# Halves of a sample group overlapped by one turn in a four-layer preact network, and layer 0's transfers moved from SyncE to GpSimd

## The chip, the cores and the metric

The kernel runs on one core of a Trainium2 chip. The metric is device time in microseconds (us) of one execution. The core has TensorE (PE in the profile) for matmuls, VectorE (DVE) and ScalarE (ACT) for elementwise work and copies out of PSUM, GpSimd (POOL), and SyncE (SP), which here only issues DMAs. Each engine works through its own instructions strictly in order, and they meet at semaphores. All data here is float32.

## The reference

The input x is (512, 16, 64, 64). Four residual layers follow each other; each adds a function of the group-normalised input (8 groups of two channels, over both channels and the 64 x 64 pixels, so each sample's statistics are its own).

```python
x = x + _L0_conv_ref(_gn(x), ...)   # a spatial transformer
x = x + _L1_conv_ref(_gn(x), ...)   # 3x3 complex convolution of the spectrum
x = x + _L2_conv_ref(_gn(x), K)     # 3x3 convolution, last row and column masked
x = x + _L3_conv_ref(_gn(x))        # gates between two halves of the channels
```

Layer 0 treats each of the 16 channels as a frame. It correlates the frame with a 28 x 28 template, takes a softmax over the 37 x 37 result, and two hidden layers and a tanh give a position z_where. At that position a 28 x 28 digit is resampled from the frame with a cubic kernel, 16 digits go through two hidden layers (400 and 200 wide) and are summed to z_what, a decoder (200, 400, 784, sigmoid) makes one digit of it, and this is resampled back into each frame at its z_where:

```python
x = softmax(fc, -1)
x = relu(x @ where_w1 + where_b1)
x = relu((x @ where_w2 + where_b2).reshape(b, t, 2, 100))
z_where = tanh(x[..., 0, :] @ where_wloc + where_bloc)
digits = vmap(vmap(lambda f, w: _st(f, w, DIGIT)))(frames, z_where)
x = relu(digits.reshape(b, t, -1) @ what_w1 + what_b1)
...
digit_recon = sigmoid((x @ dec_w3 + dec_b3).reshape(b, DIGIT, DIGIT))
frames_recon = vmap(lambda d, ws: vmap(lambda w: _st(d, w, fs))(ws))(digit_recon, z_where)
```

Layer 1 takes the real FFT of each channel, convolves real and imaginary part over the frequencies and channels with complex 3 x 3 weights (zeros beyond the edges of the spectrum), adds a bias, and transforms back. Layer 3 gates u (channels 0 to 7) by the sign of its product with v's sum over the rows, and v by u's:

```python
left_gate = relu(sign(einsum('bkmd,bkd->bkm', u, v.sum(axis=2))))[..., None]
right_gate = relu(sign(einsum('bknd,bkd->bkn', v, u.sum(axis=2))))[..., None]
return concatenate([left_gate * u, right_gate * v], axis=1)
```

## The kernel before, in words

The 512 samples go in 64 groups of 8. A group's frames lie in `raw`, its layer 0 result in `x1`, both 128 partitions x 4096 elements. Layers 1 to 3 work on halves of 4 samples; a half is the view `half(i, ...)` of `x1`, which each layer updates in place. The outer loop is over groups g; in its body each engine runs a function `turn(g, a)` with a = g + 1: layers 1, 2 and 3 of the two halves t = 2g and 2g + 1 of group g, one half after the other, and between them, as a hand-written list, the steps of layer 0 of group a (names that begin with `layer0_`). Layer 0 of group 0 stands ahead of the loop and the last group has a turn without layer 0. The order of every engine is what its own `turn` says.

Of a half, layer 1 is: group norm (`half_norm1`, statistics across partitions by a matmul with `ones`, `half_stats(t, 1)`), a DFT along one axis as 5 matmuls (`half_freq`), its copies out of PSUM into `work`, a trip to DRAM that turns the layout and pads it (`half_windows` stores `zs`, `half_windows_back` loads it), the mixing of frequencies and channels as 70 matmuls of 64 x 68 (`half_mix`), its copies into `fcb`, a second trip (`half_mixed`, `ys`, back into `work`), two small matmuls for a correction of the edges and the inverse DFT (`half_inverse`), whose result DVE adds to the half. Layer 2 is a norm, a trip (`half_columns`, `xs`), 18 matmuls (`half_conv2`), a trip back (`half_back`, `y2s`), and an add with a mask (L991). Layer 3 is a norm, sums over rows and products on DVE (`half_layer3`, `half_gate`), a matmul that sums over partitions, the gated add, transposes back to the input's layout (`half_turn`) and the store to `out` (`half_out`). One set of buffers serves all three layers, the wide `work` and the small `bsmall`, and PSUM banks 4 to 7 serve the halves' matmuls; layer 0 has banks 0 to 3.

Layer 0 of group a is in the even turn (i = 0): load of the 16 pieces of x_dram (`layer0_load`, L320) once x1 of the group before is done, squares on ACT and sums on DVE, normalised frames into `cut`, two DMAs of `cut` onto itself (`layer0_copies`, L326 and L327) so that the two halves of the partitions hold neighbouring rows, the template correlation as 60 matmuls in four pieces (`layer0_conv`, L1076) with copies into `fcb`, softmax and the first where matmuls. In the odd turn (i = 1): the rest of where, the cubic profiles and their norms (`layer0_profiles`, `layer0_norms`), their trips through DRAM (`pt` and `pd` for profiles, `rnt` and `rnd` for norms), the resampling of digits by 128 small matmuls a pass (`layer0_cut`, L1139, and `layer0_digits`), the what layers, the decoder (`layer0_dec_out`, L1198), the digit's trip (`ds`), and the pasting back (`layer0_aa` L1209, `layer0_x_turned`, `layer0_x1`). `layer0_rec` (L367) loads `pd` as 1024 rows of 64 elements in each of 8 DMAs, and `layer0_rec_norms` (L375) loads `rnd`.

All these DMAs are issued by SP, in the order of its `turn`. A wait there holds everything behind it. GpSimd has one instruction a group, the multiplication at L496 of `frm` by a part of `cut`, and issues no DMA in the loop.

## Time and profile before

The median of 3 runs is 21920.51 us, from 21915.61 to 21940.25.

| | |
|---|---|
| profiled execution, its own time | 21914.4 us |
| its span in the trace | 21912.6 us |
| PE busy (matmuls) | 12807.0 us, 58% |
| DVE busy | 9587.5 us, 44% |
| ACT busy | 6091.1 us, 28% |
| POOL busy | 358.0 us, 2% |
| period of one group | 337.2 us |

The busy shares are averages over the whole span, and since every group does the same, over each group too. No engine is busy for more than 58% of the time, so the rows to read are those that say in which order things wait for each other: the chain of waits, which goes back from the last instruction through what released each one, and the timelines, in which the idle time before an instruction stands in brackets with what ended it. A line such as L501 or L1139 can be a helper through which many steps go; the tile names tell them apart.

### The profile page before, as it was taken

What the parts mean: (1) busy time and instruction counts of PE and PEld (TensorE: products, weight loads), DVE (VectorE), ACT (ScalarE), POOL (GpSimd) and SP (SyncE); (2) the same over time, 40 slices, a digit from 0 to 9 for tenths busy, and PEclk for the clock granted to TensorE, in tenths of its full rate; (3) what the DMA queues carried; (4) which work ended last, traced back from release to release, by engine and by line L of the source; (5) the groups of instructions that cost most, each with busy time, mean ns of one, the idle gap of its engine ahead of it and who ended that gap; (6) DMA issues with size and microseconds to landing.
All of it is one profiled execution on the core that took longest, in us unless ns stands there. A gap on an engine that the chain in (4) does not pass through costs nothing.

```text
span 21912.6 us, 261312 instructions
## 1 busy us (share of the span) xinstructions
PE 12807.0 (58%) x105344; PEld 8069.7 (37%) x105344; DVE 9587.5 (44%) x11034; ACT 6091.1 (28%) x12350; POOL 358.0 (2%) x73
## 2 busy tenths in 40 slices
PE   4565566555655665556656655566556555665564
PEld 2333333333333333333333333333333333333332
DVE  3444444444344444444444444444444444444443
ACT  1222222322222223222222222222322222223222
POOL 0000000000000000000000000000000000000000
PEclk8777777777777777777777777777777777777776
DMA  3444545444445454454454444544544445444443
GB/s 75 105 103 95 109 95 108 100 102 105 101 97 107 97 108 99 101 106 99 99 108 97 104 101 97 111 97 100 106 100 104 101 97 111 97 100 105 101 104 82
DMA packets 2526010, 2208.87 MB, mean 101 GB/s; under 512 B 1262273, under 2 KB 2409040, under 8 KB 2426296
## 3 DMA queue, kind: packets, MB, share of 16 engines
q1 hardware_dynamic: 2525070, 2193.59, 46.8%
q8 instruction: 927, 15.19, 0.3%
q14 instruction: 13, 0.10, 0.0%
HBM read 1335.69 MB, written 719.30 MB: 94 GB/s over the span
## 4 chain that ended last, share of the span: by engine, by line
DMA 32%; PE 32%; DVE 18%; issue 6%; ACT 6%; SPq 5%; ACTq 0%; DVEq 0%
DMA work<-zs 9%; DMA ys<-fcb 6%; DMA work<-y2s 4%; DVE work L944 4%; DMA work<-ys 4%; PE PS L1274 4%; DMA y2s<-work 3%; PE PS L1255 3%; ACT cut L501 3%; DVE work L943 3%; PE PS L1303 3%; PE PS L1305 3%; PE PS L1304 3%; PE PS L1313 3%; PE PS L1289 3%
## 5 line engine op out<-in xcount | busy, mean ns | idle before, releaser
L1076 PE MATMUL PS<-cut,t_toep 128*111 128x416 f32 x7680 | 3002.7, 549 | 705.8 <-DMA cut<-cut 705.8
L1076 PEld LDWEIGHTS PS<-cut,t_toep 128*111 128x111 f32 x7680 | 1374.0, 181 | 2221.8 <-issue 1501.5
L978 DVE TENSOR_TENSOR x<-x,PS 128x256 f32<-128x256 f32 x1024 | 385.8, 419 | 3324.6 <-PE PS L1291 3324.6
L501 ACT ACTIVATE work<-PS 96x504 f32<-96x504 f32 (+4 forms) x1920 | 1009.7, 555 | 2798.3 <-PE PS L1305 1894.1
L1274 PE MATMUL PS<-work,mix_w 128*64 128x68 f32 x16384 | 783.2, 271 | 1402.2 <-DMA work<-zs 1402.2
L1255 PE MATMUL PS<-work,t_dft 128*128 128x469 f32 (+1 forms) x1280 | 759.0, 759 | 1237.5 <-DVE work L963 1237.5
L991 DVE SCALAR_TENSOR_TENSOR x<-work,t_live,x 128x2048 f32<-128x2048 f32 x128 | 301.0, 2351 | 2529.4 <-DMA work<-y2s 2529.4
L501 ACT ACTIVATE cut<-PS 32x112 f32<-32x112 f32 (+1 forms) x2560 | 986.8, 385 | 1048.0 <-PE PS L1139 980.2
L1274 PEld LDWEIGHTS PS<-work,mix_w 128*64 128x64 f32 x16384 | 740.2, 182 | 1438.9 <-issue 1356.5
L501 ACT ACTIVATE fcb<-PS 128x476 f32<-128x476 f32 (+2 forms) x896 | 604.9, 675 | 2366.4 <-PE PS L1274 1795.8
L615 ACT ACTIVATE work<-x,bsmall 128x64 f32<-128x64 f32 x3072 | 1066.7, 446 | 248.8 <-DVE bsmall L936 248.8
L944 DVE TENSOR_TENSOR work<-work,bsmall 128x1536 f32<-128x1536 f32 x384 | 1083.0, 2820 | 13.3
L602 ACT ACTIVATE work<-x 128x2048 f32<-128x2048 f32 x256 | 489.2, 1911 | 1651.1 <-DVE x L991 1349.5
L1139 PE MATMUL PS<-cut,frm 64*64 64x28 f32 x16384 | 610.7, 237 | 570.8 <-DMA cut<-pt 559.7
L1255 PEld LDWEIGHTS PS<-work,t_dft 128*128 128x128 f32 x1280 | 342.4, 280 | 1617.6 <-DVE work L963 1255.0
L1167 PE MATMUL PS<-cut,t_what_w 128*100 128x128 f32 x3584 | 566.3, 336 | 609.8 <-DVE cut L896 609.8
L891 DVE TENSOR_TENSOR cut<-cut,small 128x896 f32<-128x896 f32 x64 | 69.9, 1093 | 1841.5 <-DMA small<-rnt 1841.5
L923 DVE TENSOR_REDUCE bsmall<-work 128x32 f32<-128x2048 f32 x384 | 875.2, 2279 | 0.0
L943 DVE TENSOR_TENSOR work<-x,bsmall 128x1536 f32<-128x1536 f32 x384 | 817.4, 2129 | 10.9
L1139 PEld LDWEIGHTS PS<-cut,frm 64*64 64x64 f32 x16384 | 596.6, 158 | 591.1 <-issue 586.6
L1303 PE MATMUL PS<-work,t_l_taps 128*96 128x512 f32 (+1 forms) x1536 | 737.6, 562 | 124.2 <-DMA work<-xs 124.2
L1313 PE MATMUL PS<-work,t_halves 128*128 128x512 f32 x1024 | 610.5, 751 | 302.7 <-DVE work L1001 301.1
(165 smaller groups left out, 20018.8 us busy)
## 6 DMA issues: line engine op xcount, KB each, us to landing
work<-zs SPq DMA_DIRECT2D x256, 1139.0 KB, 12.4
work<-xs SPq DMA_DIRECT2D x128, 1408.0 KB, 6.9
ys<-fcb SPq DMA_DIRECT2D x256, 578.0 KB, 7.9
cut<-cut SPq DMA_DIRECT2D x128, 1056.0 KB, 9.5
y2s<-work SPq DMA_DIRECT2D x128, 1056.0 KB, 5.6
raw<-x_dram SPq DMA_DIRECT2D x1024, 128.0 KB, 2.8
frm<-pd SPq DMA_DIRECT2D x512, 256.0 KB, 7.6
cut<-rnd SPq DMA_DIRECT2D x512, 256.0 KB, 9.9
```

Of the source, the lines that this page charges most:

```text
L501: return nc.scalar.activation(o, i, ACT.Copy)
L615: ins = nc.scalar.activation(view(work, XNB + frames * p + (1 if step > 1 else N) * s_, (step, 64)), half(i, 512 * p + 64 * s_, (1, 64)), ...
L923: nc.vector.tensor_reduce(view(bsmall, BST + pairs, (1, pairs)), view(work, SQ, (64, pairs), (1, 64)), AX, ALU.add).then_inc(on["b_sums"], 1)
L943: blink(nc.vector.tensor_tensor(dst, source, wide(BRS), ALU.mult), t)
L944: nc.vector.tensor_tensor(dst, dst, wide(BNM), ALU.add).then_inc(on["b_xn_ready"], 1)
L1076: ins = mm(bank(j, 0, CM, 0, (XS, 32), (1, XS)), view(tab["toep"], CM * e, (1, CM)), view(cut, 1 + FS * 32 * j + XP * (PAIRED[e] % 3) + PA ...
L1139: ins = mm(bank(2 * (t4 % 2) + u, 64 * u, 64 * u + 64, 28 * j, (1, D)), rows(frm, 64 * u, 64 * u + 64, 64 * (8 * s_ + 4 * q2 + r), (1, 64) ...
L1255: mm(bank(4 + k % 4, 0, 128, 0, (1, w)), tab["dft"][:, :], view(work, XNB + 7 * NA * k, (1, w)), start=True, stop=True).then_inc(on["dft"], 1)
L1274: ins = mm(o, l, row(r_), start=j == 0 and m == 0, stop=m == len(terms) - 1 and n1 > 0, skip_group_check=True)
L1289: mm(bank(4 + k, 0, 128, 256 * j, (1, 256)), tab["idft"][:, :], view(work, YK + 2 * SH * NH * (2 * k + j), (NH, 2 * SH), (1, 32)), start=j ...
L1303: mm(bank(b, 0, 96, 0, (1, N * m)), tap(1), view(work, v, (1, N * m)), start=True, stop=False, skip_group_check=True)
L1313: mm(bank(4 + k, 0, 128, 0, (1, 512)), tab["halves"][:, :], view(work, PRODS + 512 * k, (1, 512)), start=True, stop=True).then_inc(on["gat ...
```

## The change

The samples, groups, matmul forms and the arithmetic stay, but for the few forms named below. What changes is which halves stand beside each other, who has which buffer, and who issues what.

*Two streams.* `turn` now takes a group, a half i and two flags. It runs layer 1 of half u = 2g + i (functions `first_...`) and layers 2 and 3 of the half before it, t = u - 1 (functions `second_...`), interleaved by hand with the steps of layer 0 of group a = g + 1. The loop body is an even and an odd turn; ahead of it stand a turn with layer 1 only and one with both, behind it two turns without layer 0 and one with layers 2 and 3 only. Layer 1 has buffers `wa` and `asmall`, layers 2 and 3 have `work`, `bsmall` and, for the statistics of layer 2, `msmall`. Layer 1's matmuls use PSUM banks 4 and 5, those of layers 2 and 3 banks 6 and 7, so each PE step waits for a copy from its third bank on, where it had waited from its fifth. `x1` has three places for halves instead of two: layer 0 writes places 0 and 1, `first_inverse` reads place i and writes its sum to place 2i, and the layers behind work there (`slot`).

*Buffers.* `where_w1` and `dec_w3`, which had stood in SBUF each for itself, share `wbig` and are reloaded in each group (`layer0_where_w` from a DRAM copy `ww` made at the start, `layer0_dec_w` from the input). `cut` is smaller; the correlation's result goes from `fcb` into `cut`, the norms' rows and the digits share a place that `layer0_cut` has read before (hence the added wait for `o1` in `layer0_norms_back`), and RBY shares the place of AA.

*Layer 0's transfers.* The functions `layer0_load` to `layer0_digit` of SP's program stand in GpSimd's now, in the order of its own `turn_even` and `turn_odd`, with L496's multiplication as `layer0_wrx` (L515). `layer0_copies` makes four DMAs of a quarter each instead of two of a half, each as soon as its quarter is normalised. SP keeps the halves' DMAs and the output.

*Order.* The steps of layer 0 stand at other places. `layer0_conv(a, 2)`, `(a, 3)`, the softmax and the where matmuls are in the odd turn; `layer0_what` to `layer0_x1(a, 0)` stand at the odd turn's end, behind both streams. On ACT `second_squares` (L720) stands ahead of `first_mix`'s copies. On DVE the product with two tables in layer 1's norm is two instructions instead of one. The correction of layer 1's edges is one matmul from a gathered copy of two columns instead of two.

```diff
@@ PE @@
-            def turn(g, a):
-                for i in range(2):
-                    t = g * 2 + i if isinstance(g, int) else pe.snap(g * 2 + i)
-                    first, second = a is not None and i == 0, a is not None and i == 1
-                    if i == 0:
-                        layer0_x_turned(g, 1)
...
+            def turn(g, a, i, ahead, behind):
+                u = g * 2 + i if isinstance(g, int) else pe.snap(g * 2 + i)
+                t = u - 1 if isinstance(g, int) else pe.snap(g * 2 + i - 1)
+                slot = 2 * (1 - i)
+                first, second = a is not None and i == 0, a is not None and i == 1
+                if behind:
+                    second_stats(t, 2)
+                if ahead and i == 0:
+                    layer0_x_turned(g, 1)
+                    layer0_x1(g, 1)
+                if second:
+                    layer0_conv(a, 2)
+                if ahead:
+                    first_stats(u)
+                if second:
+                    layer0_conv(a, 3)
+                if ahead:
+                    first_freq(u)
+                if first:
+                    layer0_stats(a)
+                if second:
+                    layer0_max(a)
+                    layer0_spread(a)
+                if behind:
+                    second_conv2(t)
+                if second:
+                    layer0_where(a)
+                    layer0_where_rest(a)
+                    layer0_where_deep(a)
+                if ahead:
+                    first_mix(u)
+                if behind:
+                    second_stats(t, 3)
+                if first:
+                    layer0_conv(a, 0)
+                if second:
+                    layer0_profiles(a)
+                    layer0_norms(a)
+                if ahead:
+                    first_inverse(u)
+                if second:
+                    layer0_cut(a, 0, 4)
+                if behind:
+                    second_gate(t)
+                if first:
+                    layer0_conv(a, 1)
+                if second:
+                    layer0_digits(a, 0)
+                    layer0_digits(a, 2)
+                if behind:
+                    second_turn(t, slot)
+                if second:
+                    layer0_what(a)
+                    layer0_what_deep(a)
+                    layer0_dec(a)
+                    layer0_dec_out(a)
+                    layer0_aa(a)
+                    layer0_x_turned(a, 0)
+                    layer0_x1(a, 0)
@@ DVE @@
...
+                if behind:
+                    second_norm(t, slot, 2)
+                if ahead:
+                    first_norm(u, i)
+                if first:
+                    layer0_norm(a)
+                    layer0_copies(a, 0)
+                    layer0_copies(a, 1)
+                if second:
+                    layer0_max(a)
+                    layer0_diag(a)
+                    layer0_shift(a)
+                if behind:
+                    second_edge(t)
+                if second:
+                    layer0_where(a)
+                if behind:
+                    second_layer3(t, slot)
+                if second:
+                    layer0_profiles(a)
+                if ahead:
+                    first_inverse(u, i)
+                if first:
+                    layer0_copies(a, 2)
+                if second:
+                    layer0_cut_norms(a)
+                if behind:
+                    second_gate(t, slot)
+                if first:
+                    layer0_copies(a, 3)
+                if second:
+                    layer0_digits(a)
+                    layer0_what(a)
+                    layer0_dec(a)
+                    layer0_aa(a)
@@ ACT @@
...
+                    first_freq(u)
+                if first:
+                    layer0_squares(a)
+                if second:
+                    layer0_conv(a, 3)
+                    layer0_exp(a)
+                if behind:
+                    second_conv2(t)
+                if second:
+                    layer0_hidden(a)
+                if behind:
+                    second_squares(t, slot)
+                if ahead:
+                    first_mix(u)
+                if behind:
+                    second_root(t, 3)
+                    second_rest(t, slot, 3)
...
@@ SP @@
+            def turn(g, i, ahead, behind):
+                u = g * 2 + i if isinstance(g, int) else sp.snap(g * 2 + i)
+                t = u - 1 if isinstance(g, int) else sp.snap(g * 2 + i - 1)
+                if behind:
                     half_columns(t)
+                if ahead:
+                    half_windows(u)
+                    half_windows_back(u)
+                if behind:
                     half_back(t)
+                if ahead:
+                    half_mixed(u)
+                if behind:
                     half_out(t)
@@ GpSimd @@
+            def layer0_copies(a, q):
+                pool.wait_ge(on["xd_copied"], a * per["xd_copied"] + q + 1)
+                passed(pool)
...
+            def layer0_where_w(a):
+                pool.wait_ge(on["dec_out"], a * per["dec_out"])
+                passed(pool)
+                pool.dma_start(rows(wbig, 0, WROWS, 0, (1, XS * (2 * HID + 1))), ww).then_inc(on["where_w_loaded"], 16)
...
+            def layer0_norms_back(a):
+                pool.wait_ge(on["norms_stored"], a * per["norms_stored"] + per["norms_stored"])
+                passed(pool)
+                pool.wait_ge(on["o1"], a * per["o1"] + per["o1"])
+                passed(pool)
...
+            def turn_even(a):
+                layer0_load(a, False)
+                layer0_where_w(a)
+                layer0_copies(a, 0)
+                layer0_copies(a, 1)
+                layer0_copies(a, 2)
+
+            def turn_odd(a):
+                layer0_copies(a, 3)
+                layer0_profiles(a)
+                layer0_profiles_back(a, 0)
+                layer0_norms(a)
+                layer0_profiles_back(a, 1)
+                layer0_dec_w(a)
+                layer0_norms_back(a)
+                layer0_rec(a)
+                layer0_rec_norms(a)
+                layer0_wrx(a)
+                layer0_digit(a)
```

In the loop's even turn, PE before the change comes from layer 0's statistics (L1067) straight to `half_mix` (L1274, with the bias L1276), a quarter of the correlation (L1076) and the edge correction and inverse (L1284, L1289) of the same half:

```order
L1066 REGISTER_ALU
L1067 MATMUL PS<-small,t_halves 128x64
L1259 ISA
L1260 REGISTER_ALU
L1274 MATMUL PS<-work,mix_w 64x68
L1276 MATMUL PS<-t_ones,t_l_bias 64x68
L1274 MATMUL PS<-work,mix_w 64x68 x63
L1274 MATMUL PS<-work,mix_e 64x68 x5
L1072 ISA
L1076 MATMUL PS<-cut,t_toep 111x416 x13
L1281 ISA
```

After it, the last of conv2's six blocks (L1421 to L1423, of half t) stands between the statistics and `first_mix` of half u (L1390 and L1392), and the statistics of half t's layer-3 norm (L1362) follow before the correlation (L1182):

```order
L1422 MATMUL PS<-work,t_l_taps 96x4x63
L1423 MATMUL PS<-work,t_l_taps 96x4x63
L1375 ISA
L1376 REGISTER_ALU
L1390 MATMUL PS<-wa,mix_w 64x68
L1392 MATMUL PS<-t_ones,t_l_bias 64x68
L1390 MATMUL PS<-wa,mix_w 64x68 x63
L1390 MATMUL PS<-wa,mix_e 64x68 x5
L1361 REGISTER_ALU
L1362 MATMUL PS<-bsmall,t_ones 128x64
L1180 ISA
L1182 MATMUL PS<-cut,t_toep 111x416 x15
```

The numbers at the lines' starts are lines of the kernel after; ISA and REGISTER_ALU are waits and loop arithmetic. conv2's blocks for t have moved ahead of the mixing of u.

At the end of the odd turn, PE before the change has what_deep, the decoder, `layer0_dec_out` (L1198) and `layer0_aa` (L1209) between conv2 (L1303 to L1305), a layer norm's statistics (L1246) and the gate (L1313):

```order
L1305 MATMUL PS<-work,t_l_taps 96x4x63
L1174 MATMUL PS<-big,t_what_w 100x128 x8
L1181 MATMUL PS<-big,t_what_wloc 10x8 x2
L1185 MATMUL PS<-big,t_dec_w 100x8 x2
L1190 MATMUL PS<-big,t_dec_w 100x8 x8
L1198 MATMUL PS<-t_dec_w,d 8x392 x8
L1246 MATMUL PS<-bsmall,t_ones 128x64
L1209 MATMUL PS<-frm,digit 128x256 x8
L1313 MATMUL PS<-work,t_halves 128x512 x4
L1224 MATMUL PS<-t_ident,raw 128x64 x32
L1238 MATMUL PS<-cut,frm 64x64 x64
L1321 MATMUL PS<-t_ident,x 128x128 x16
```

After it, the gate (L1433) is followed by the digits (L1266) and the turn (L1443), and from `layer0_what` (L1275) to `layer0_x1` (L1348) there is only layer 0:

```order
L1433 MATMUL PS<-work,t_halves 128x512 x4
L1266 MATMUL PS<-cut 32x28 x128
L1443 MATMUL PS<-t_ident,x 128x128 x16
L1275 MATMUL PS<-cut,t_what_w 100x128 x28
L1282 MATMUL PS<-big,t_what_w 100x128 x8
L1289 MATMUL PS<-big,t_what_wloc 10x8 x2
L1293 MATMUL PS<-big,t_dec_w 100x8 x2
L1298 MATMUL PS<-big,t_dec_w 100x8 x8
L1308 MATMUL PS<-wbig,d 8x392 x8
L1319 MATMUL PS<-frm,digit 128x256 x8
L1334 MATMUL PS<-t_ident,raw 128x64 x32
L1348 MATMUL PS<-cut,frm 64x64 x64
```

The steps from L1275 to L1348 have lost the streams' steps between them.

On ACT in the even turn, before, after layer 0's squares (L508) and root (L511) come the five copies of `half_mix` into `fcb`, and then the correction's copy of the same half:

```order
L501 ACTIVATE work<-PS 128x268
L507 ISA
L508 ACTIVATE frm<-raw 128x4096
L509 REGISTER_ALU
L511 ACTIVATE small<-small 128x32
L501 ACTIVATE fcb<-PS 128x68x7 x4
L501 ACTIVATE fcb<-PS 128x68x6
L639 REGISTER_ALU
L501 ACTIVATE bsmall<-PS 128x128
```

After, the copy of conv2's last block of half t, then the squares of t's layer-3 norm (L720), then the five copies of `first_mix` (into `fcb`) of half u, then the root and scales of t's norm (L674, L682):

```order
L551 ACTIVATE work<-PS 96x8x63
L714 REGISTER_ALU
L551 ACTIVATE work<-PS 96x4x63
L720 ACTIVATE work<-x 128x2048
L551 ACTIVATE fcb<-PS 128x68x7 x4
L551 ACTIVATE fcb<-PS 128x68x6
L672 REGISTER_ALU
L674 ACTIVATE bsmall<-bsmall 128x32
L682 ACTIVATE work<-x,bsmall 128x64 x8
```

L720 has come ahead of the copies on which `first_mix` and the ys trip of half u wait.

## Rows read from the trace of the kernel before

**Rows 1.** The page, section 4: shares of the chain that ended last.
```profile
DMA 32%; PE 32%; DVE 18%; issue 6%; ACT 6%; SPq 5%; ACTq 0%; DVEq 0%
```

**Rows 2.** Busy time in one period, 10377.09 to 10714.62 us.
```profile
core 0: us, PE busy (x) PEld busy (x) DVE busy (x) ACT busy (x) POOL busy (x), PEclk, DMA share, GB/s
10377.09:10714.62 337.53, 200.67 (x1646) 125.86 (x1646) 149.43 (x172) 95.21 (x193) 5.60 (x1) 0.75 0.47 102
```

**Rows 3.** One line's instructions: DVE L896, once a group.
```profile
engine op xcount: duration ns min/median/max, first and last start us, forms
L896 DVE TENSOR_TENSOR cut<-cut x64: 1091/1093/1094, 277.0 to 21521.5; 128x896 f32<-128x896 f32 x64
```

**Rows 4.** Chain in order of time, 10300 to 10660: start, us, what.
```profile
10333.45 7.46 DMA ys<-fcb
...
10478.70 13.51 DMA work<-zs
...
10501.13 13.48 DMA ys<-fcb
...
10516.07 6.64 DMA work<-ys
...
10542.73 5.73 DMA xs<-work
...
10569.75 6.43 DMA y2s<-work
...
10576.78 6.76 DMA work<-y2s
```

**Rows 5.** Timeline of PE, 10300 to 10660: start, us, what, idle before.
```profile
10378.24 9.13 PE L1167 MATMUL PS<-cut,t_what_w 128*100 128x128 f32 x56 [9.60 <-DVE cut L896]
...
10401.23 1.91 PE L1174 MATMUL PS<-big,t_what_w 100*100 100x128 f32 x16
...
10408.41 8.52 PE L1198 MATMUL PS<-t_dec_w,d 101*8 101x392 f32 x16 [0.83 <-ACT d L586]
...
10428.35 5.37 PE L1209 MATMUL PS<-frm,digit 128*128 128x256 f32 x16 [5.52 <-DMA digit<-ds]
...
10449.15 0.69 PE L1246 MATMUL PS<-bsmall,t_ones 128*128 128x64 f32 x2
...
10464.36 6.29 PE L1255 MATMUL PS<-work,t_dft 128*128 128x469 f32 x10 [12.34 <-DVE work L963]
10479.10 0.69 PE L1067 MATMUL PS<-small,t_halves 128*128 128x64 f32 x2 [8.44 <-DVE small L806]
...
10531.47 1.02 PE L1291 MATMUL PS<-t_sel,bsmall 128*128 128x512 f32 x2
...
10536.59 17.23 PE L1076 MATMUL PS<-cut,t_toep 128*111 128x416 f32 x46
10554.91 1.10 PE L1303 MATMUL PS<-work,t_l_taps 128*96 128x512 f32 x2 [1.08 <-DMA work<-xs]
```

**Rows 6.** The page, section 5: groups; busy us, mean ns, idle before.
```profile
L991 DVE SCALAR_TENSOR_TENSOR x<-work,t_live,x 128x2048 f32<-128x2048 f32 x128 | 301.0, 2351 | 2529.4 <-DMA work<-y2s 2529.4
...
L501 ACT ACTIVATE fcb<-PS 128x476 f32<-128x476 f32 (+2 forms) x896 | 604.9, 675 | 2366.4 <-PE PS L1274 1795.8
...
L602 ACT ACTIVATE work<-x 128x2048 f32<-128x2048 f32 x256 | 489.2, 1911 | 1651.1 <-DVE x L991 1349.5
L1139 PE MATMUL PS<-cut,frm 64*64 64x28 f32 x16384 | 610.7, 237 | 570.8 <-DMA cut<-pt 559.7
```

**Rows 7.** Timelines of DVE and ACT, 10447 to 10800.
```profile
10540.36 1.76 DVE L944 TENSOR_TENSOR work<-work,bsmall 128x1536 f32<-128x1536 f32 x1
...
10764.07 5.94 DVE L944 TENSOR_TENSOR work<-work,bsmall 128x1536 f32<-128x1536 f32 x1
...
10708.84 5.75 ACT L501 ACTIVATE cut<-PS 32x112 f32<-32x112 f32 x16
```

**Rows 8.** Timeline of SP's queue, 10100 to 10460.
```profile
10114.68 13.33 SPq L320 DMA_DIRECT2D raw<-x_dram  x16
...
10379.26 15.53 SPq L367 DMA_DIRECT2D frm<-pd  x8
```

**Rows 9.** Groups of instructions, POOL.
```profile
L496 POOL TENSOR_TENSOR frm<-frm,cut 128x2048 f32<-128x2048 f32 x64 | 356.5, 5571 | 21216.4 <-DMA cut<-rnd 21216.4
```

More of the change, by code:

```diff
@@ L225, in program @@
             tab[n] = sb("t_" + n, int(np.prod(shape[1:])))
+        tab["where_w1"] = tab["dec_w3"] = wbig = sb("wbig", 4 * D * D)
         mix_w = sb("mix_w", N * 64)
@@ L1038, in _ @@
             layer0_norm(0)
-            layer0_copies(0)
+            for q in range(4):
+                layer0_copies(0, q)
             layer0_max(0)
@@ L1385, in _ @@
             layer0_stats(0)
-            layer0_conv(0, 0, 4 * TAPS)
+            for j in range(4):
+                layer0_conv(0, j)
             layer0_max(0)
```

816 lines of the change are left out of this document (393 added, 423 removed).

## The prediction, on record before the kernel ran

> **What bounds the kernel now.** I began with the chain that ended last. Its shares [rows 1] put 32% of the span on DMA, 32% on PE and 18% on DVE: no engine is the bound, the work passes from one to the next. One period of the loop, between two runs of the same DVE instruction, says it again: PE 200.7 us busy of 337.5, DVE 149.4, ACT 95.2, DMA share 0.47 [rows 2]. That instruction runs 64 times from 277.0 to 21521.5 us [rows 3], so a group takes (21521.5 - 277.0) / 63 = 337.2 us, and 277.0 + 391.1 = 668 us lie around the 63 periods. The span is 21912.6 us, the profiled execution's own time 21914.4, the median of the runs 21920.5: 0.03% apart, so sums made against the span can be read against the median.
>
> Then I walked along one group. Each half does layer 1 (zs and ys go to DRAM and back), then layer 2 (xs, y2s), then layer 3, and each trip stands bare in the chain: zs load 13.5 us, ys store 7.5 alone and 13.5 behind the cut copies, ys load 6.6, y2s 6.4 and 6.8 [rows 4]. Layer 0 of the next group fills part of the gaps.
>
> **What the change can hide, and what it uncovers.** Layer 1 of half u stands beside layers 2 and 3 of half u-1, so the zs trip gets cover from conv2, and the xs trip from the layer-1 norm. But all engines are in order, and three couplings keep a turn from being as short as its longer stream. (1) PE has layer0_stats ahead of conv2. (2) ACT has second_squares, which waits for the y2s trip, ahead of first_mix's copies; PE can fill two banks of the five and stops. So the ys trip begins only after the y2s trip: these two are still in series. (3) At the end of the odd turn nothing of the two streams is left between second_turn and the next group's x1; the old order had conv2, layer 3 and the gate there. That tail is bare, and DVE's next second_norm is queued behind it.
>
> I sum the after-group along its last-ending waits, from the end of layer0_x1(a, 0). Even turn. Layer-2 norm: from the last inverse matmul's start plus 0.9 to the xs store 10.4 us; layer-1 norm: from the statistics' matmul at 10449.15 to the DFT at 10464.36, 15.2, with two reductions over 2048 elements ahead of it (as one L991 pass, 2.3 each): 30 in all [rows 4 to 6]. DFT 6.3, then the wait of 8.4 for the squares and their sum, and 0.7: 15.4. conv2 with its last copy, from 10554.91 to the y2s store at 10569.75: 14.8 [rows 4, 5]. y2s trip 6.4 + 0.5 + 6.8, and half of the 6.0 us that the ys store lost behind two whole cut copies (13.5 against 7.5), since two of four quarter copies are in flight: 16.8 [rows 4]. L991 2.4, squares 1.9, five copies of 0.7, 0.7 of waits: 8.5 [rows 6]. ys trip 7.5 + 1.5 + 6.6: 16. Correction and inverse, from the ys load's end at 10522.7 to 10532.4: 9.6. Gate, one conv quarter (30 x 0.375 = 11.3, by the 46 of 17.23) and the turn, some 18. Together 129.
>
> Odd turn: the norms 30, DFT 6.3, maximum and shift 4.5 (estimate, 1664 elements twice), conv2 14.8, y2s trip 13.8; layer 3's pass, two reductions, scales and normalising (8), products 2.4 and the profile arithmetic 5, in all 22.5; the PE-ACT-DVE exchange to the norms 6.7 (estimate); inverse 8; layer0_cut 610.7 / 64 = 9.5 [rows 6]; the wait for the norms' loads, which are now queued behind the last cut (their place in cut is shared), and the gate, 9.9; digits with 2 x 5.75 of ACT copies, 13.5 [rows 7]. Together 139.5.
>
> Tail: half a turn 2, what 9.1 and 1.5 to its copies, what_deep to dec_out 7.2 (10401.23 to 10408.41) and 1, dec_out 8.5, tanh with its table load and the sigmoid 2.9, the digit's store and load 5.5 as the idle time before L1209 shows, 4.5 more for POOL's issues, aa 5.4, x_turned and x1 4.3: 52 [rows 5]. The sum is 320.5.
>
> **POOL's issues.** No row shows a DMA issued from POOL. Below, it costs what SP pays: 16 raw issues of 512 rows in 13.3 us (0.83 each), eight frm<-pd of 1024 rows in 15.5 (1.94): 0.3 us and 1.6 ns a row [rows 8]. The only POOL row is L496, 5.57 us for 2048 elements, 2.7 ns an element [rows 9]. Above, I let a row cost two such steps, one for each side, 5.4 ns, and 1 us fixed: 3.8 and 6.5 us. I take one step and SP's fixed part (1.7 and 3.1), the nearest row of POOL itself. Then the 16 raw loads end some 32 us into the even turn, where DVE comes to layer0_norm at 30, and frm's eight end before what_h1 is there; both are covered. About seven hops of layer 0 in series (quarter copies, pt out and in, rnt, ds out and in) get 0.5 us each: 3.5. The group is 324 us. In return SP no longer holds half_windows behind 13.3 us of raw issues; that was hidden already.
>
> DVE's L944 took 5.94 us beside POOL's L496, 1.76 alone [rows 7, 9]; L496 now falls into the tail, where DVE is idle, and that price goes (it is in the 337, not in my sum). The Trainium skill (SBUF — State Buffer, § SBUF: two separate sides) says that a DMA issued from GpSimd waits for its descriptors while DVE runs a two-port operation such as an fp32 copy. The twelve layer0 copies of a group are the ones it would touch, and POOL waits for these in any case, so the sum stays at 324. The skill's DMA: Bandwidth & Descriptors (§ Specifications) gives about 1 us to the first byte from GpSimd against 0.6 from SP; by this the seven hops cost 2.8 instead of 3.5. No run here shows either.
>
> **Two edits with one answer.** where_w1 and dec_w3 share wbig, so 1.2 and 1.4 MB more come per group; at the 102 GB/s mean this is 26 us of transfer beside others, issued after x1 and after where_h1, each 100 us ahead of its reader. Two PSUM banks for each stream instead of four: conv2 and inverse stay PE-bound (0.6 of copy to 2.6 of matmul), gate gains 2.4 us of wait, in the sum.
>
> **The ends.** One extra half-turn at the end, but two turns without layer 0 that now overlap: 640 instead of 668. 63 x 324 + 640 = 21,052, say 21,050 us, 4.0% below the median.
>
> **Rivals.** *POOL is the bound (slower).* At 3.8 and 6.5 us an issue the raw loads take 61 us against the 32 that DVE leaves them: +29. frm's eight take 52 against 25, with 6 of slack: +21. The eight cut<-rnd, the norms' and the digit's issues add some 7. 324 + 57 = 381, 63 x 381 + 640 = 24,640. It decides from about 1 us and 2.6 ns a row: then the group is back at 337. For it: 16,384 rows a group change queue, and both large sets stand before a reader with little slack. Against: only its price is unknown. *The trips collide.* Now two streams and POOL share the DMA engines at 0.47 busy; the 6.0 us that one store lost could come at four trips of a group instead of half at one: +21, 345, 22,375, slower by 2.1%; at two trips more it is near a tie. *TensorE warms.* The granted clock was 0.75 over the period [rows 2], that is about half the time at each of 1.2 and 2.4 GHz; the DFT after 12.3 us of idle took 1.47 ns a column and record, conv 0.90 [rows 5]. If the denser order keeps the DFTs, mix, what and dec_out at the upper level: 2 x 2.4 for the DFTs and, as estimates, 3 each for mix, what and dec_out, 14 less: 310, 20,170. Against: each of them still stands behind a trip or an exchange of small steps.
>
> **Chances.** Forecast 0.42, POOL 0.30, collisions 0.13, warm 0.15. Range: the warm case less 1% below, the POOL case above: 19,950 to 24,650; the likeliest case's own range is 20,500 to 21,600. A measurement here tells 0.2% from nothing. Faster: 0.42 + 0.15 and a fifth of the collisions, 0.60; the same 0.04; slower 0.36.
>
> **What would show it.** Right: a period near 324; PE idle before L1390's second part put on ACT's copies (about 20 us in even turns); xs and zs loads gone from the chain; 50 us at the group's end in which only layer 0 runs; DVE's wait at layer 0's first reduction under 4 us. Wrong: raw<-x_dram or frm<-pd as releasers of 10 us and more a group (POOL), y2s and ys trips over 18 us each (collisions), a granted clock above 0.85 (warm).

## The result, and the profile after

The changed kernel takes 22,459.81 us (median of 4 runs, 22,456.48 to 22,461.99) against 21,928.31 us before on the same chip: a ratio of 1.0242, with a 95% interval from 1.0225 to 1.026. It is slower by 2.4%, where 4.0% faster was forecast. The time lies in the stated range and near that of one rival, the colliding trips (22,375), but, as the runs below show, for another reason.

| | before | after |
|---|---|---|
| profiled execution, its span | 21912.6 us | 22454.8 us |
| PE busy | 12807.0 us, 58% | 14822.4 us, 66% |
| DVE busy | 9587.5 us, 44% | 9408.5 us, 42% |
| granted clock over one period | 0.75 | 0.71 |
| period of one group | 337.2 us | 347.2 us |
| around the 63 periods | 668 us | 583 us |

The page of the changed kernel, its engines and the shares of the chain that ended last:

```profile
PE 14822.4 (66%) x105088; PEld 8902.1 (40%) x105088; DVE 9408.5 (42%) x11162; ACT 5992.2 (27%) x12352; POOL 2663.7 (12%) x3912
...
PE 50%; DVE 19%; DMA 14%; ACT 8%; issue 7%; POOL 1%; SPq 1%; POOLq 0%; DVEq 0%; ACTq 0%
```

In [rows 1] DMA and PE had 32% each. The DMA share has fallen to 14%: the trips are hidden, as the change means them to be. PE has risen to 50%, though it runs 256 matmuls fewer. The line that comes once a group, and the period between two of its runs (columns as in [rows 2, 3]):

```profile
L966 DVE TENSOR_TENSOR cut<-cut x64: 1091/1092/1093, 209.6 to 22081.2; 128x896 f32<-128x896 f32 x64
```

```profile
9915.78:10263.68 347.90, 232.19 (x1642) 139.44 (x1642) 146.51 (x174) 93.60 (x193) 41.82 (x61) 0.71 0.48 106
```

(22081.2 - 209.6) / 63 = 347.2 us. PE idles 116 us of a period instead of 137, so the overlap did take 21 us of idle time out; but PE is busy 232 us instead of 201, so 31 us of busy time came in. The groups of PE say where (busy us, mean ns | idle before, and what ended it):

```profile
L1406 PE MATMUL PS<-wa,t_idft 128*128 128x256 f32 x2048 | 1062.4, 674 | 46.9 <-ACT asmall L551 46.9
...
L1408 PE MATMUL PS<-t_sel,asmall 32*128 32x512 f32 x1024 | 1060.5, 1137 | 0.0
...
L1247 PE MATMUL PS<-cut,frm 64*64 64x28 f32 x16384 | 887.2, 284 | 5.3 <-DMA cut<-pt 4.7 <-issue 0.5
```

Before, the inverse DFT with its edge matmul (L1289, L1291) and the cut (L1139, 610.7 us in [rows 6]) had as many matmuls:

```profile
L1289 PE MATMUL PS<-work,t_idft 128*128 128x256 f32 x2048 | 648.4, 446 | 48.3 <-ACT bsmall L501 48.3
L1291 PE MATMUL PS<-t_sel,bsmall 128*128 128x512 f32 x1024 | 609.0, 681 | 0.0
```

The three lines have gained 1,142 us, 18 us a group, more than the 10 us by which the period grew. The inverse of one even turn in the timeline (start, us, what, idle before):

```profile
10068.38 0.77 PE L1400 MATMUL PS<-t_idft,asmall 128*128 128x128 f32 x2 [5.27 <-ACT asmall L551]
10069.51 2.07 PE L1406 MATMUL PS<-wa,t_idft 128*128 128x256 f32 x4 [0.37 <-ACT asmall L551]
10071.52 2.07 PE L1408 MATMUL PS<-t_sel,asmall 32*128 32x512 f32 x2
...
10081.53 2.08 PE L1406 MATMUL PS<-wa,t_idft 128*128 128x256 f32 x4
10083.54 2.07 PE L1408 MATMUL PS<-t_sel,asmall 32*128 32x512 f32 x2
```

The last edge matmul of a half took 1.02 us before (L1291 in [rows 5]) and takes 2.07 now. The stretches from the first of these to the cut's end, odd turn, with the granted clock as the third number from the right:

```profile
10207.79:10223.81 16.02, 16.02 (x24) 6.68 (x25) 4.31 (x9) 1.89 (x3) 1.11 (x3) 0.50 0.70 174
10223.81:10237.67 13.86, 13.86 (x258) 13.80 (x257) 1.44 (x3) 3.86 (x7) 0.00 (x0) 0.50 0.01 2
```

PE worked for 30 us without a gap and its clock stayed at the lower of its two levels, 1.2 GHz. (Below, cold is this level and warm the upper one, 2.4 GHz.) Before, the inverse of an odd turn had begun cold as well, but the clock rose after its first pair:

```profile
10687.09 2.08 PE L1289 MATMUL PS<-work,t_idft 128*128 128x256 f32 x4 [0.38 <-ACT bsmall L501]
10688.96 1.91 PE L1291 MATMUL PS<-t_sel,bsmall 128*128 128x512 f32 x2
10690.67 1.27 PE L1289 MATMUL PS<-work,t_idft 128*128 128x256 f32 x4
10691.77 1.02 PE L1291 MATMUL PS<-t_sel,bsmall 128*128 128x512 f32 x2
```

The form in L1408 is the difference that catches the eye: 32*128 and 32x512, where L1291 in [rows 5] has 128*128 and 128x512. To make the table `sel` smaller, the edge matmul contracts over 32 partitions now. Among the forms that the section on the change names, this one is missing.

### The profile page after: what moved, and what is told of

The parts are those of the page before. It is cut to its first block, busy times and chain, and to the rows that moved or that the text cites. A ratio compares the mean times of both kernels' runs of the same rounds, so it can differ in the third digit from the quotient of the medians.

```text
span 22454.8 us, 262898 instructions
## 1 busy us (share of the span) xinstructions
PE 14822.4 (66%) x105088; PEld 8902.1 (40%) x105088; DVE 9408.5 (42%) x11162; ACT 5992.2 (27%) x12352; POOL 2663.7 (12%) x3912
## 4 chain that ended last, share of the span: by engine, by line
PE 50%; DVE 19%; DMA 14%; ACT 8%; issue 7%; POOL 1%; SPq 1%; POOLq 0%; DVEq 0%; ACTq 0%
PE PS L1182 7%; PE PS L1406 5%; PE PS L1408 5%; DMA y2s<-work 4%; PE PS L1247 4%; DMA work<-y2s 4%; PE PS L1371 3%; PE PS L1421 3%; PE PS L1422 3%; PE PS L1423 3%; ACT cut L551 3%; PE PS L1390 3%; PE PS L1308 2%; PE PS L1275 2%; DMA ys<-fcb 2%
## 5 line engine op out<-in xcount | busy, mean ns | idle before, releaser
L1182 PE MATMUL PS<-cut,t_toep 128*111 128x416 f32 x7680 | 2968.2, 544 | 17.3 <-DMA cut<-cut 17.3
L551 ACT ACTIVATE cut<-PS 32x112 f32<-32x112 f32 (+2 forms) x2816 | 1218.1, 433 | 3327.8 <-PE PS L1182 1858.3
L1390 PE MATMUL PS<-wa,mix_w 128*64 128x68 f32 x16384 | 850.9, 282 | 1682.5 <-ACT fcb L551 1654.8
L1182 PEld LDWEIGHTS PS<-cut,t_toep 128*111 128x111 f32 x7680 | 1357.1, 179 | 1500.8 <-issue 1483.2
L1371 PE MATMUL PS<-wa,t_dft 128*128 128x469 f32 (+1 forms) x1280 | 754.3, 754 | 1182.5 <-DVE wa L1021 1182.5
L1390 PEld LDWEIGHTS PS<-wa,mix_w 128*64 128x64 f32 x16384 | 791.6, 191 | 1735.7 <-ACT fcb L551 1674.5
L551 ACT ACTIVATE work<-PS 96x504 f32<-96x504 f32 (+2 forms) x1280 | 713.6, 576 | 1511.9 <-PE PS L1423 1393.2
L1406 PE MATMUL PS<-wa,t_idft 128*128 128x256 f32 x2048 | 1062.4, 674 | 46.9 <-ACT asmall L551 46.9
L1433 PE MATMUL PS<-work,t_halves 128*128 128x512 f32 x1024 | 860.5, 989 | 318.6 <-DVE work L1095 311.4
L1408 PE MATMUL PS<-t_sel,asmall 32*128 32x512 f32 x1024 | 1060.5, 1137 | 0.0
L1247 PEld LDWEIGHTS PS<-cut,frm 64*64 64x64 f32 x16384 | 879.0, 223 | 100.4 <-issue 100.4
L1406 PEld LDWEIGHTS PS<-wa,t_idft 128*128 128x128 f32 x2048 | 601.4, 324 | 754.2 <-issue 577.4
L1247 PE MATMUL PS<-cut,frm 64*64 64x28 f32 x16384 | 887.2, 284 | 5.3 <-DMA cut<-pt 4.7
L1421 PE MATMUL PS<-work,t_l_taps 128*96 128x512 f32 (+1 forms) x1536 | 856.7, 643 | 18.7 <-DMA work<-xs 18.7
L425 POOL DMA_DIRECT2D raw<-x_dram x1024 | 695.1, 687 | 1148.6 <-PE PS L1348 792.9
L1422 PE MATMUL PS<-work,t_l_taps 128*96 128x504 f32 (+1 forms) x1536 | 810.4, 612 | 0.0
```

The source lines that it names most:

```text
L425: pool.dma_start(rows(raw, 64 * u, 64 * u + 64, 512 * s, (64, 8), (1, 64)), d).then_inc(on["raw_loaded"], 16)
L551: return nc.scalar.activation(o, i, ACT.Copy)
L1182: ins = mm(bank(j, 0, CM, 0, (XS, 32), (1, XS)), view(tab["toep"], CM * e, (1, CM)), view(cut, 1 + FSL * (j % 2) + XP * (PAIRED[e] % 3) + ...
L1247: ins = mm(bank(2 * (t4 % 2) + u, 64 * u, 64 * u + 64, 28 * j, (1, D)), rows(frm, 64 * u, 64 * u + 64, 64 * (8 * s_ + 4 * q2 + r), (1, 64) ...
L1371: mm(bank(4 + k % 2, 0, 128, 0, (1, w)), tab["dft"][:, :], view(wa, XNB + 7 * NA * k, (1, w)), start=True, stop=True).then_inc(on["dft"], 1)
L1390: ins = mm(o, l, row(r_), start=j == 0 and m == 0, stop=m == len(terms) - 1 and n1 > 0, skip_group_check=True)
```

## The experiments

### Is it the 32-row matmul?

Two theories: (A) the 32-row matmuls keep the clock at its lower level; (B) the inverse is cold because of the wait ahead of it, or because it has two banks instead of four. e1 changes the form in the changed kernel, e2 in the kernel before.

```diff
@@ e1: the changed kernel, first_inverse @@
-                    mm(bank(4 + k % 2, 0, 128, 0, (1, 512)), rows(asmall, 32 * k, 32 * k + 32, ES, (1, 128)), rows(tab["sel"], 32 * k, 32 * k + 32, 0, (1, 512)),
+                    mm(bank(4 + k % 2, 0, 128, 0, (1, 512)), view(asmall, ES, (1, 128)), view(tab["sel"], 0, (1, 512)),
@@ e2: the kernel before, half_inverse @@
-                    mm(bank(4 + k, 0, 128, 0, (1, 512)), view(bsmall, ES, (1, 128)), view(tab["sel"], 512 * k, (1, 512)), ...
+                    mm(bank(4 + k, 0, 128, 0, (1, 512)), rows(bsmall, 32 * k, 32 * k + 32, ES, (1, 128)), rows(tab["sel"], 32 * k, 32 * k + 32, 512 * k, (1, 512)), ...
```

> The changed kernel with one edit: the edge matmul of the inverse (L1408) contracts over all 128 partitions instead of 32, with the same 512 columns (it adds the terms of the other blocks too, so the edge terms of the output are not the reference's). Theory A (the 32-row matmuls keep TensorE's clock at its lower level through the inverse, and the cut and the gate behind it start cold too): the inverse falls from 16.1 us to about 9.5 in each half, the cut from 13.8 to about 9.6, the gate's first part from 3.8 to 2; some 20 us a group, a period of about 327 instead of 347.2 and a time of about 21,200 us. Theory B (the inverse is cold because of the wait for ys ahead of it, or because its banks are two instead of four): nothing changes, 22,460 us.

Measured, e1: 21,148.11 us, a ratio to before of 0.9645 (0.9629 to 0.9661). The period is (20794.4 - 209.5) / 63 = 326.7 us. The odd turn's inverse and cut in e1's trace, columns as above:

```profile
9945.18:9954.30 9.12, 9.12 (x24) 5.63 (x25) 4.32 (x9) 1.90 (x3) 1.11 (x3) 0.77 1.04 238
9954.30:9961.89 7.59, 7.59 (x258) 7.55 (x257) 1.44 (x3) 3.87 (x7) 0.00 (x0) 1.00 0.35 87
```

The inverse takes 9.1 us for 16.0, the cut behind it 7.6 for 13.9; the even turn's inverse takes 8.6 (10140.53 to 10149.17) for 16.0. That is 6.9 + 6.3 + 7.4 = 20.6 us a group, and the period fell by 20.4. That the two agree so closely is in part chance, for the gate behind the inverse gains too: L1433 takes 3.1 us a group less, and PE waits 3.7 us a group longer for VectorE ahead of it. But nothing other than the one form was changed, so all of the 20.4 us come from it.

> The kernel before with one edit: the edge matmul of the inverse (L1291) contracts over 32 partitions instead of 128 (the rest of the edge terms is left out). Theory A: the inverse, now 9.6 us of which the last 6 are warm, takes 16 to 17 us in both halves as in the changed kernel, and what stands behind it starts cold: 14 to 18 us a group, 22,800 to 23,050 us. Theory B: no change, 21,920 us.

Measured, e2: 22,733.45 us, ratio 1.0363 (1.0345 to 1.038). (A) again, a little under its range, and the trace says why. The two inverses of a group in e2:

```profile
10601.88:10610.33 8.45, 8.45 (x24) 3.87 (x25) 4.32 (x9) 1.89 (x3) 0.00 (x0) 1.00 0.01 2
10767.46:10783.50 16.04, 16.04 (x26) 6.70 (x26) 4.32 (x9) 1.89 (x3) 0.00 (x0) 0.50 0.00 0
```

In the odd turn the inverse comes after 10.82 us of idle and is cold to its end. In this even turn it comes 1.53 us after the correlation and was warm when it began; the 32-row form did not pull the clock down in these 8.4 us. So two things come together in the changed kernel: the wait leaves the inverse cold at its start, and the 32-row form keeps the clock from rising. It did not make a risen clock fall. e1 sums four blocks instead of one, so the next kernel has a 128-row form with the changed kernel's own sum, to see that the values play no part:

```diff
@@ e5: the changed kernel, ScalarE's first_inverse @@
-                copy(view(asmall, ES, (1, 128)), bank(4, 0, 128, 0, (1, 128))).then_inc(on["corr_copied"], 1)
+                for k in range(4):
+                    nc.scalar.activation(view(fcb, 128 * k, (1, 128)), bank(4, 0, 128, 0, (1, 128)), ACT.Identity, scale=view(tab["mask4"], k, (1, 1))).then_inc(on["corr_copied"], 1)
@@ TensorE's first_inverse @@
-                    mm(..., rows(asmall, 32 * k, 32 * k + 32, ES, (1, 128)), rows(tab["sel"], 32 * k, 32 * k + 32, 0, (1, 512)),
+                    mm(..., view(fcb, 128 * k, (1, 128)), view(tab["sel"], 0, (1, 512)),
```

> The changed kernel with a 128-row edge matmul whose result is the same: ScalarE writes the edge terms four times into fcb, which is free then, each time scaled by a column that is one on 32 partitions and zero elsewhere, and L1408's place contracts over all 128 partitions. Four copies of some 0.35 us instead of one: 2.2 us a group on the path beside what the 128-row form gave alone (21,148 us), so 21,290 us, between 21,150 and 21,400. If the form with other values had been faster for another reason than its rows (for instance values of zero), it stays at 22,460.

Measured, e5: 21,183.32 us, ratio 0.9667 (0.9651 to 0.9684). Three quarters of the weights are zeros here, and the gain is the same: it is the form's rows, not the values. The four copies cost less than I had put down (327.2 a group against 326.7).

### The trips that stayed in series

> The changed kernel with first_mix's copies ahead of second_squares on ScalarE, nothing else. My theory of the series of trips: PE no longer stops for 18.9 us (even) and 7.1 us (odd) in L1390, the ys trip begins some 16 us earlier and runs beside the y2s trip. In the even turn the inverse then waits for DVE's layer-3 work instead of the ys load, about 7 us earlier; in the odd turn the layer-3 work and the profiles are last in any case, 0 to 2 us. A group of 338 to 341 us, 21,900 to 22,080 us. Rival: the two trips now share the DMA engines and each grows by 4 us or more, so that the group stays within 2 us of 347.2, 22,330 to 22,590 us.

```diff
@@ ScalarE's turn @@
-                if behind:
-                    second_squares(t, slot)
                 if ahead:
                     first_mix(u)
+                if behind:
+                    second_squares(t, slot)
```

Measured, e3: 21,659.18 us, ratio 0.988 (0.9863 to 0.9896), a period of 334.9. The wait before it, on the page of the changed kernel (the last numbers: idle before, and what ended it):

```profile
L1390 PE MATMUL PS<-wa,mix_w 128*64 128x68 f32 x16384 | 850.9, 282 | 1682.5 <-ACT fcb L551 1654.8
```

These 12.9 us a half are gone in e3. The gain, 12.3 us a group, is more than the 6 to 9 I expected. Even turn of e3:

```profile
10034.87 0.69 PE L1362 MATMUL PS<-bsmall,t_ones 128*128 128x64 f32 x2 [20.05 <-DVE bsmall L1054]
10035.35 14.08 PE L1182 MATMUL PS<-cut,t_toep 128*111 128x416 f32 x30
10050.69 0.46 PE L1400 MATMUL PS<-t_idft,asmall 128*128 128x128 f32 x2 [1.26 <-ACT asmall L551]
10051.52 1.13 PE L1406 MATMUL PS<-wa,t_idft 128*128 128x256 f32 x4 [0.36 <-ACT asmall L551]
10052.58 1.12 PE L1408 MATMUL PS<-t_sel,asmall 32*128 32x512 f32 x2
```

The ys trip ends while the correlation runs, the inverse stands 1.3 us behind the correlation instead of 5.3, and runs warm: 8.4 us for 16.0. This is the excess, as in e2's even turn: over the whole trace L1406 and L1408 take 5.4 us a group less, which I had not counted. PE's wait is DVE's layer-3 statistics now (20.05 us, in the first row). The ys store, which has the y2s load beside it, has a median of 7.3 us to landing for 6.2, and the y2s trip of this turn takes 17.6 us for 15.8: 1 to 2 us and not the 4 of my rival. The second stretch where an order held an engine was the gate behind the norms' loads:

> The changed kernel with second_gate ahead of layer0_cut_norms on VectorE in the odd turn, nothing else. If the wait for GpSimd's eight issues (4.0 us of them in the chain) and their landing is what stands between the cut and the digits, the 4.7 us idle in L1433 goes and the group falls by 4 to 5 us, 22,140 to 22,210 us. Rival: the digits' end needs the norms as well or ScalarE's copies set the pace, then 0 to 1 us, 22,400 to 22,460 us.

```diff
@@ VectorE's turn @@
-                if second:
-                    layer0_cut_norms(a)
                 if behind:
                     second_gate(t, slot)
+                if second:
+                    layer0_cut_norms(a)
```

Measured, e4: 22,034.36 us, ratio 1.005 (1.0034 to 1.0067), 340.5 a group: 6.7 us less. The chain of the changed kernel in this place (start, us, what):

```profile
10237.76 0.54 issue
10238.30 0.52 POOL cut L481
10238.82 0.52 POOL small L482
...
10241.36 0.50 POOL cut L481
10241.86 2.22 DMA small<-rnt
10244.10 1.10 DVE cut L961
10245.23 0.70 DVE work L1095
10246.07 3.70 PE PS L1433 x4
```

From the cut's end to L961's end stand 7.5 us of loads' issues, landing and product, which the gate had no need of. I had counted only the 4.7 us that PE idles, and of these 4.6 go. The rest of the 6.7 is in e4's groups: L1433 itself takes 1.3 us a group less (775.5 us in all for 860.5), and PE idles 0.7 less ahead of the digits (L1266).

### Together

> The masked 128-row form, with first_mix's copies ahead of second_squares on ScalarE and second_gate ahead of layer0_cut_norms on VectorE. If the three gains are of different stretches they add: 12.7 and 6.7 us a group below the masked form alone, 20,070 us (20,000 to 20,200). Rival: part of the 12.7 and 6.7 came from TensorE warming in stretches that the 128-row form warms already; then they are about 7 and 4.7 as I had worked them out from idle times alone, 20,550 us.

Measured, e6: 20,122.34 us, ratio 0.9185 (0.917 to 0.92), 310.7 a group. Below e5 this is 16.5 us a group, between the two theories, nearer to the sum (19.0) than to the idle times alone. The rival's mechanism is there: of e3's gain 5.4 us were L1406 and L1408, and in e6 these lines fall by only 0.8 below e5, which had them warm already.

> The kernel with these three edits and a fourth: layer 0's profiles and norms ahead of the layer-3 norm on TensorE, VectorE and ScalarE in the odd turn, so that they run beside the y2s trip. TensorE's 12.7 us idle in front of L1221 goes, the layer-3 work starts 6 to 8 us later; net 5 to 8 us a group below the kernel with three edits, 320 to 500 us less. Rival: DVE is the bound of this stretch and holds the same work in either order, 0 to 2 us.

```diff
@@ VectorE's turn (and in the same way TensorE's and ScalarE's, ahead of the layer-3 norm) @@
+                if second:
+                    layer0_profiles(a)
                 if behind:
                     second_layer3(t, slot)
-                if second:
-                    layer0_profiles(a)
```

Measured, e7: 19,684.81 us, ratio 0.8985 (0.897 to 0.9): 7.0 us a group below e6, as expected. PE's wait for the profiles falls by 11.5 us a group, and 7.4 of them come back as a longer wait ahead of the inverse; the rest is 2.7 us a group less of busy time. With the digit's trip from ScalarE (next) as a fifth edit:

> The kernel with four edits (masked 128-row edge matmul, mix copies first, gate before norms, profiles early) and the digit's trip from ScalarE as a fifth. The tail is in series with everything, so the 3.1 us a group that the fifth gave alone (22,264 against 22,460 us) should be there in full: 19,490 us, 19,460 to 19,520. Rival: a warmer or colder TensorE in the tail takes part of it, 19,550 to 19,680.

Measured, e10: 19,575.25 us, ratio 0.8929 (0.8914 to 0.8944), 10.7% faster than the kernel before and the best of all. The fifth edit gave 1.7 us a group here instead of the 3.0 it gave alone, which is the time of the rival. PE does wait 2.3 us less for the digit ahead of L1321 (6.5 us instead of 8.8); but it is busy 12797.8 us for 12758.9 in e7 with as many matmuls, 0.6 us a group more, at a granted clock of 0.784 for 0.786. In the changed kernel the same edit had lowered its busy time, by 0.2 us a group.

### GpSimd as the issuer

> The changed kernel with the digit's store and its four loads issued by ScalarE instead of GpSimd, nothing else. It measures the term of GpSimd's issues in the tail: the idle time in front of L1319 (8.8 us, where the kernel before had 5.5 behind SP's issues) falls to 5.5 to 6.5, 2.3 to 3.3 us a group, 22,250 to 22,315 us. Rival: the time is the DMAs' own and not the queue's; within 0.5 us a group, 22,430 to 22,460.

```diff
@@ layer0_digit moved from GpSimd's program to ScalarE's, behind layer0_dec_out @@
-                pool.wait_ge(on["dec_sig"], a * per["dec_sig"] + 1)
...
+                act.wait_ge(on["dec_sig"], a * per["dec_sig"] + 1)
```

Measured, e8: 22,264.33 us, ratio 1.0162 (1.0145 to 1.0179): 3.0 us a group, as expected. The chain through this trip, first in the changed kernel, then in e8:

```profile
9946.14 0.55 issue
9946.68 1.99 DMA ds<-cut
...
9948.71 0.60 issue
9949.31 1.43 POOL digit L508 x3
...
9951.24 2.11 DMA digit<-ds
```

```profile
10207.23 1.62 DMA ds<-cut
...
10208.94 0.31 ACTq L642
...
10209.28 0.44 ACTq L642
...
10209.75 0.44 ACTq L642
...
10210.22 1.66 DMA digit<-ds
```

Each of the two GpSimd hops has 0.55 to 0.60 us ahead of its issue where ScalarE's have 0.06, and its DMA takes 0.4 us longer. The Trainium skill (DMA: Bandwidth & Descriptors, § Specifications) gives about 1 us to the first byte from GpSimd and 0.6 from the hardware's queues; the 0.37 and 0.45 between these rows agree with it.

> The kernel before with one part of the change alone: layer 0's loads and stores issued by GpSimd, in the same order among themselves, and SyncE with the halves' DMAs only. It prices GpSimd's issues where nothing else differs. Theory A (GpSimd's issues cost about what SyncE's do): the hops of layer 0 that stand in the chain cost 0.5 us more each, and SyncE's zs load in the odd turn is no longer behind five issues of layer 0 (4.6 us); between -5 and +3 us a group, 21,600 to 22,100 us. Theory B (my largest rival, GpSimd's issues as the bound): at least +20 us a group, 23,200 us or more.

Measured, e9: 22,842.07 us, ratio 1.0416 (1.0399 to 1.0434): 4.2% slower, which neither theory had. GpSimd's issues are not slow. In the changed kernel they take (timeline, start, us, what):

```profile
9964.46 5.43 POOL L425 DMA_DIRECT2D raw<-x_dram  x8 [12.61 <-PE PS L1348]
...
10242.38 6.26 POOL L491 DMA_DIRECT2D frm<-pd  x8
```

0.68 us for each raw load and 0.78 for each frm load, less than SP's 0.83 and 1.94 [rows 8]. Two loads of the halves are longer in e9's chain, odd turn:

```profile
10715.71 23.82 DMA work<-zs
...
10747.50 7.33 DMA ys<-fcb
...
10756.28 13.92 DMA work<-ys
```

In the odd turn before the zs load took 16.9 us and the ys load 6.3. SP's one queue had kept layer 0's transfers apart from the halves': it issued frm<-pd only behind the xs trip, and took 15 us over it. GpSimd issues the 2 MB as soon as the cut is done, in 6.2 us, beside the ys load. What the longer loads cost is read from PE's waits, the last number of these groups of e9:

```profile
L1282 PE MATMUL PS<-t_idft,work 128*64 128x128 f32 x512 | 78.8, 397 | 1205.5 <-DMA work<-ys 1204.8
L1137 PE MATMUL PS<-cut,frm 64*64 64x28 f32 x16384 | 606.6, 237 | 812.6 <-DMA cut<-pt 812.6
```

Before, these were 781.0 and 559.7 us. So PE waits 6.6 us a group more for the ys load and 4.0 more for layer 0's own cut<-pt, and besides 1.5 more for the digit and only 1.2 more for the zs load, together 13.3 of the 13.6 us by which the period of the profiled execution grew. The 4.0 us belong to a trip that GpSimd issues itself: the pt store has a median of 4.9 us to landing for 2.4, and the first cut<-pt load 9.2 for 5.3. Whether that is GpSimd's queue or the halves' transfers beside them, no run separates. e11 gives the old order of the frm loads back:

```diff
@@ e11: e9, GpSimd's program, for all groups but the first @@
+                    pool.wait_ge(on["xn2_stored"], a * 2 * per["xn2_stored"])
+                    passed(pool)
                 layer0_rec(a)
```

> The kernel before with layer 0's DMAs from GpSimd, as measured (22,842 us, 14.5 us a group above before), and one wait more: GpSimd issues the eight frm<-pd loads only after the xs store of the same odd turn, which is where SyncE's order had held them. Theory (the cost is not the issues but what they overlap: 2 MB of frm<-pd now run beside the ys load, which took 13.9 us in place of 6.3): the ys load falls back to 6 to 8 us, 6 to 8 us a group, 22,340 to 22,470 us. Rival (GpSimd's issues themselves, or the smaller part of the DMA engines' time that SyncE's queue gets): no change, 22,800 us.

Measured, e11: 22,642.59 us, ratio 1.0334 (1.0317 to 1.0352). The ys load is back at 6.0 us and PE's wait for it fell by 7.1 us a group, as expected; but the xs load beside the frm loads took 8.9 us and the y2s store 9.2:

```profile
10692.95 6.04 DMA work<-ys
...
10729.74 8.89 DMA work<-xs
10753.52 9.15 DMA y2s<-work
```

PE waits 2.3 us a group more ahead of conv2 (L1304) and 1.8 more ahead of the norms' statistics (L1247), and conv2 itself takes 1.0 more. Only 3.2 us a group were left of the gain. So half of the theory holds: the transfers collide, and moving them moves the collision. The zs load's 23.7 us in e11 is as long as in e9; which of the loads beside it costs this I did not separate.

## Why the prediction was wrong

The structure of the prediction held in the main, and one form did not. Term by term, measured in the group from 9963.6 to 10264.4 us and, for the tail, from 9916.4 to 9963.6:

| term | forecast | measured |
|---|---|---|
| even: norms to the DFT | 30 | 30.1 |
| even: DFT, wait for the squares | 15.4 | 14.8 |
| conv2, even and odd | 14.8 each | 17.4, 17.1 |
| y2s trip, even and odd | 16.8, 13.8 | 15.8, 13.1 |
| even: L991's line to the ys store | 8.5 | 11.1 |
| even: ys trip | 16 | 15.0 |
| **correction and inverse, even** | **9.6** | **17.8** |
| even: gate, correlation, turn | 18 | 21.2 |
| odd: norms, DFT, maximum | 40.8 | 38.8 |
| odd: layer 3, exchange | 29.2 | 30.9 |
| **inverse, odd** | **8** | **17.2** |
| **cut** | **9.5** | **13.9** |
| odd: norms' loads and gate | 9.9 | 12.0 |
| odd: digits | 13.5 | 14.6 |
| tail | 52 | 47.2 |

**The step that failed** is "correction and inverse 9.6 ... inverse 8", and with it "layer0_cut 9.5". I took them from rows of before, in which the edge matmul had 128 rows, and put nothing down for the smaller `sel`, though the two kernels differ in this form. The three bold terms are 21.8 us too small together. With 128 rows (e1) they measure 28.3 us for the 27.1 forecast, and the group falls by 20.4; e2 takes 12.9 to 13.2 us a group (22,733 against 21,920 us; periods 350.4 against 337.2) when the form is put into the kernel before. With 128 rows the change gives nearly what was forecast: 326.7 us a group for 324, 21,148 us for 21,050. That it comes so near is in part luck. The other terms miss by up to 4.9 us and cancel: conv2 4.9, L991's line to the ys store 2.6 and the even turn's end 3.2 us too small, the tail 4.8 and the odd norms 2.0 too large. The 3.5 us for seven hops of GpSimd are in no row of the table; what these hops took is inside the measured terms.

**The couplings.** All three are in the trace. (1) conv2 stands behind layer0_stats. (2) PE stops in L1390 for ScalarE's copies, 18.9 us in the even turn where some 20 were forecast; e3 shows its price, 12.3 us. (3) The tail has only layer 0; it was 5 us shorter than forecast, and with 8.8 us before the digit's matmul (10 forecast, 5.5 and 4.5).

**Small terms.** conv2 was priced warm, and its first three matmul pairs are cold, 1.9 us each for 1.0; the step is 2.6 and 2.3 us longer than forecast. In L991's line the five copies were put at 3.5 us; the 80 matmuls of L1390 that PE still has to do there after its wait take 5.1. The norms' loads were named and under-sized by 2 us; e4 shows that they need not be in the path at all. Around the 63 periods 640 us were forecast and 583 measured.

**The rivals.** *POOL is the bound*: its condition was 1 us and 2.6 ns a row; the rows above give 0.68 us for 512 rows and 0.78 for 1024. It did not come, and my middle value (1.7 and 3.1) was far too high as well. *The trips collide*: its time is 85 us from the measured one, and yet it is not what happened. In the changed kernel the trips are as long as forecast (15.8, 15.0 and 13.1 us). In the order of the kernel before the same issues from GpSimd do collide (e9: 6.6 us a group for the ys load), which I had not asked. *TensorE warms* was the right question with the wrong sign: the granted clock fell from 0.75 to 0.71, and it is 0.76 in e1 and 0.78 in e10. The signs that I had listed did tell these apart: the xs and zs loads have left the chain, neither the y2s nor the ys trip is over 18 us, no raw or frm load releases a wait of PE; but among them there was none for a clock below that of before.

**L944's price.** It went where the multiplication was moved out of its way: in e9 the same DVE instruction (L942 there) takes 819.4 us in all for 1083.0, 4.1 us a group, and the whole of DVE fell from 9587.5 to 9408.5 us in the changed kernel. It was in the period of before and not in my sum, as forecast.

## What to carry to other kernels

Where a change alters the form of a matmul (partitions contracted, columns, weights), its rows of before are no longer a price, even with the same count and the same columns: look at the duration of the form at both clock levels and ask whether the clock still rises in a stretch made of it. When PE is busier after a change without more matmuls, compare the mean duration of each line in both traces before looking for waits. A queue that issues in order also keeps transfers apart; moving half of them to another queue takes that away, and what is slowed shows in the durations of the other half. What it costs shows only in the waits: e9's zs load was 6.9 us longer in the turn shown, and PE waited 1.2 us a group more for it.

## What the runs showed of the hardware

Alternating 32-row and 128-row matmuls, at 100% PE busy, ran at a granted clock of 0.50 for the whole 16.0 us of the inverse, and the 64-row matmuls of the cut behind it for another 13.9; with 128 rows in their place the clock rose after the first pair and the cut ran at 1.00. Whether the cut's 64-row form alone would hold a clock down was not tried; in e1 it began at the upper level. The Trainium skill (TensorE: Matmul & The Clock Gate, § What's actually happening) says that the clock follows how busy PE is; these rows show an engine that the profile calls fully busy and whose clock did not follow, so here the measurement decides. Once it was up it stayed up through 8.4 us of the same form (e2, e3).

GpSimd issued a load of 512 rows in 0.68 us and one of 1024 rows in 0.78, where SyncE took 0.83 and 1.94. Its single hops in the digit's trip are slower than ScalarE's, by about 1 us each from the event to the data (e8).
